# Cross-attention phase: how the router's base rows and token ranks are computed

**Trace summary.** The page is one execution under the profiler, slowest core; times in us unless marked ns, Lnnn a source line. Parts: engine busy times, 40 slices in busy tenths (PEclk is TensorE's granted clock), DMA queues, the critical chain, the costliest instruction groups (busy, mean ns, idle before and its releaser), DMA issues. The chain is left out here.

```text
span 2165.8 us, 34295 instructions
## 1 busy us (share of the span) xinstructions
PE 1954.0 (90%) x10249; PEld 1450.7 (67%) x10249; DVE 1286.0 (59%) x3621; ACT 983.9 (45%) x2471; POOL 951.5 (44%) x1900
## 2 busy tenths in 40 slices
PE   4699999999999999999999999768999999788898
PEld 3577677667667667757757767438888888655443
DVE  5476476467567557557647646327888888735401
ACT  2455355445446436536535636327565655223210
POOL 2354454454454455455454435427555656220000
PEclk9799999999999999999999999879887878579999
DMA  5612111111211211121121121030123212140000
GB/s 201 245 59 88 61 67 60 70 69 59 89 69 59 80 66 72 60 79 59 71 88 59 50 72 65 10 95 28 36 78 123 70 53 64 69 181 1 0 1 19
DMA packets 60098, 154.08 MB, mean 71 GB/s; under 512 B 11347, under 2 KB 12371, under 8 KB 51336
## 3 DMA queue, kind: packets, MB, share of 16 engines
q1 hardware_dynamic: 59272, 149.78, 19.8%
q0 software_dynamic: 640, 2.10, 0.3%
HBM read 125.64 MB, written 26.21 MB: 70 GB/s over the span
## 5 line engine op out<-in xcount | busy, mean ns | idle before, releaser
L479 POOL TENSOR_TENSOR units<-units,fixed 128x1 f32<-128x1 f32 (+1 forms) x384 | 232.8, 606 | 644.4 <-ACT probs L544 644.3
L544 ACT ACTIVATE probs<-probs,units 128x512 f32<-128x512 f32 (+3 forms) x512 | 284.9, 557 | 492.2 <-DVE units L654 492.2
L662 DVE TENSOR_TENSOR pt_lo<-pt_bank,pt_hi 128x512 fp32r<-128x512 f32 (+2 forms) x384 | 223.0, 599 | 182.6 <-ACT pt_hi L554 181.8
L484 POOL TENSOR_SCALAR probs<-probs,units 128x512 f32<-128x512 f32 (+3 forms) x512 | 276.7, 547 | 0.0
L786 PE MATMUL pt_bank<-ident,probs 128*128 128x128 f32 x1280 | 189.5, 286 | 61.3 <-POOL probs L484 57.3
L654 DVE CUSTOM_DVE_ANT_0 probs<-s_bank,bias 128x512 f32<-128x512 f32 (+3 forms) x512 | 227.1, 487 | 13.3 <-issue 13.1
L761 PE MATMUL pj_bank<-ht_hi,wqk 128*128 128x512 f32 x512 | 221.0, 432 | 9.7 <-DMA wqk<-wqk_split 8.0
L843 PE MATMUL pj_bank<-w_o,o_t 128*128 128x512 f32 x512 | 225.7, 592 | 1.4 <-DVE o_t L667 1.4
L762 PE MATMUL pj_bank<-ht_hi,wqk 128*128 128x512 f32 x512 | 207.5, 405 | 0.0
L763 PE MATMUL pj_bank<-ht_lo,wqk 128*128 128x512 f32 x512 | 207.3, 405 | 0.0
L786 PEld LDWEIGHTS pt_bank<-ident,probs 128*128 128x128 f32 x1280 | 139.6, 143 | 97.5 <-issue 61.5
(11 more groups left out here) (258 smaller groups left out, 3916.8 us busy)
## 6 DMA issues: line engine op xcount, KB each, us to landing
wqk<-wqk_split SPq DMA_DIRECT2D x63, 1024.0 KB, 4.9
xt<-x SPq DMA_DIRECT2D x36, 256.0 KB, 2.9
xb<-in_x SPq DMA_DIRECT2D x8, 1024.0 KB, 7.1
wqk_split<-w_stage SPq DMA_DIRECT2D x16, 512.0 KB, 6.0
xr<-in_x SPq DMA_DIRECT2D x32, 256.0 KB, 4.4
x<-xr SPq DMA_DIRECT2D x32, 256.0 KB, 2.1
am<-in_L_ffn_attention_mask SPq DMA_DIRECT2D x8, 1024.0 KB, 5.2
out<-x SPq DMA_DIRECT2D x32, 256.0 KB, 2.1
```

Source lines behind the costliest of these rows:

```text
L479: nc.gpsimd.tensor_tensor(rden[:, slot, 0:k], den[:, slot, 0:k], minus[:, 0:k], ALU.pow).then_inc(rden_ready, 1)
L484: ins = nc.gpsimd.tensor_scalar(probs[:, slot, c0:c0 + nk], probs[:, slot, c0:c0 + nk], rden[:, slot, k:k + 1], 1.0, ALU.mult, ALU.mult)
L544: ins = nc.scalar.activation(probs[:, slot, c0:c0 + nk], probs[:, slot, c0:c0 + nk], ACT.Exp, bias=nmax[:, slot, k:k + 1], scale=-1.0, acc ...
L662: nc.vector.tensor_tensor(dst, src, hi.bitcast(F32), ALU.subtract).then_inc(pt_taken, 1)
```

**Timings so far.**

| what | value |
|---|---|
| runs | 2170.39, 2175.17, 2175.69 us; median 2175.17 us |
| profiled execution | 2167.51 us, span 2165.8 us |
| TensorE, VectorE, ScalarE, GpSimd busy | 90%, 59%, 45%, 44% of the span |
| mean granted TensorE clock | 0.928 of full speed |

**Computes.**

```python
x = x + _L0_attn_ref(_layernorm(x), ...)
x = x + _L0_xattn_ref(ctx_1024, ctx_1024, _layernorm(x), mask, Wq, Wk, Wv)
x = x + _L0_ffn_ref(_layernorm(x), ...)

def _L0_ffn_ref(x, ...):
    weights = (x @ router_w)[..., 0] + router_b[0]
    k = int(CAP * s)
    topv, topi = jax.lax.top_k(weights, k)
    thr = topv[:, -1]
    sel_mask = (weights > thr[:, None]).astype(x.dtype)
    kc = k - 1
    sel_idx = jnp.sort(topi[:, :kc], axis=1)
    ...
    out = jnp.zeros_like(x).at[bidx, sel_idx].set(proc)
    return out + x * (1.0 - sel_mask)[..., None]
```

**Patch.**

`base` moves from VectorE to ScalarE. Instead of x2 + stay * xl2, from two arrays, it is x2 * (1 + stay * rs) + stay * nb, with rs and nb the scale and bias of the layer norm, so a scale and a bias per row are worked out first (`keep`). The scales of the second norm are kept for two batches instead of one.

The ranks lose the third of their passes per tile (scores at or above the token's own). The second pass multiplies equality by a weight of 1 for tokens that are not earlier and 1024 for earlier ones, and stores both counts in one sum; `pick` separates them with a rounding constant. `pick` has five small operations before the selection instead of two, and four behind `picked`. The array `before` becomes bf16.

```diff
@@ -903,6 +903,8 @@
 
 KEEP = 64
 NSEL = B * KEEP
+ROUNDING = 1.5 * 2.0 ** 23
+EARLIER = 1024.0
 SLOTS = 2 * TT
 
 
@@ -1006,15 +1008,16 @@
         xl2 = sb("xl2", [P, 2, TT, D])
         row_s = sb("x_row_s", [P, S])
         junk = sb("x_junk", [P, S], BF16)
-        before = sb("x_before", [P, S + P * (TT - 1)], I8)
+        before = sb("x_before", [P, S + P * (TT - 1)], BF16)
         slots = sb("slots", [P, KEEP])
         bn, mv = sb("x_bn", [P, 2, TT, 6]), sb("x_mv", [P, 2, TT, 2])
         half, minus, eps_ln = (sb(n, [P, TT]) for n in ("x_half", "x_minus", "x_eps"))
         idle_v, at_start = sb("idle_v", [P, 2]), sb("at_start", [P, 2 * TT])
-        scales = sb("scales", [P, 2, 3, TT])
+        scales = sb("scales", [P, 3, 3, TT])
+        keep = sb("keep", [P, 2, TT])
         RS, NM, NB = range(3)
         info = sb("info", [P, 2, TT, 3])
-        cnt = sb("x_cnt", [P, 3, TT])
+        cnt = sb("x_cnt", [P, 4, TT])
         stay = sb("stay", [P, TT])
         sel = sb("sel", [P, TT, KEEP])
 
@@ -1025,6 +1028,7 @@
         base_out = [[sem(f"base_out{p}{t}") for t in range(TT)] for p in range(2)]
         cx_in, am_in, pos_in, const_in, later_in = (
             sem(n) for n in ("cx_in", "am_in", "pos_in", "x_const_in", "later_in"))
+        keep_ready = sem("keep_ready")
         w_in, made, pool_step, dve_step = sem("w_in"), sem("x_made"), sem("x_pool_step"), sem("x_dve_step")
         wq_turned, wq_copied = sem("wq_turned"), sem("wq_copied")
         stats_ready, scales_ready, scales2_ready, xl_ready, turned, t_copied = (
@@ -1163,7 +1167,7 @@
             done = Tally(pool_step)
             nc.gpsimd.memset(w_bd[:, :, :], 0.0).then_inc(made, 1)
             done.mark(nc.gpsimd.memset(ident[:, :], 0.0))
-            done.mark(nc.gpsimd.memset(before[:, :], 1.0))
+            done.mark(nc.gpsimd.memset(before[:, :], EARLIER))
             for tile, value in ((half, -0.5), (minus, -1.0), (eps_ln, EPS_LN)):
                 nc.gpsimd.memset(tile[:, :], value).then_inc(made, 1)
             nc.gpsimd.memset(qk_bd[:, :, :, :, :], 0.0).then_inc(made, 1)
@@ -1175,7 +1179,7 @@
             done.wait(pl)
             nc.gpsimd.affine_select(out=ident[:, :], in_=ident[:, :], compare_op=ALU.not_equal, fill=1.0, base=0,
                                     pattern=[[-1, P]], channel_multiplier=1).then_inc(made, 1)
-            nc.gpsimd.affine_select(out=before[:, :], in_=before[:, :], compare_op=ALU.is_gt, fill=0.0,
+            nc.gpsimd.affine_select(out=before[:, :], in_=before[:, :], compare_op=ALU.is_gt, fill=1.0,
                                     base=P * (TT - 1), pattern=[[-1, S + P * (TT - 1)]],
                                     channel_multiplier=1).then_inc(made, 1)
             pl.wait_ge(made, N_MADE)
@@ -1184,9 +1188,9 @@
                 done.mark(ins)
                 done.wait(pl)
 
-            def scale(r, tiles, ready):
-
-                rs, nm, nb = (scales[:, r, k, tiles] for k in (RS, NM, NB))
+            def scale(r, to, tiles, ready):
+
+                rs, nm, nb = (scales[:, to, k, tiles] for k in (RS, NM, NB))
                 step(nc.gpsimd.tensor_tensor(rs, mv[:, r, tiles, 1], eps_ln[:, tiles], ALU.add))
                 step(nc.gpsimd.tensor_tensor(rs, rs, half[:, tiles], ALU.pow))
                 step(nc.gpsimd.tensor_tensor(nm, minus[:, tiles], mv[:, r, tiles, 0], ALU.mult))
@@ -1195,7 +1199,7 @@
             def work(kind, i, n):
                 if kind == "stats":
                     pl.wait_ge(stats_ready, n.count(1, 1))
-                    scale(0, slice(0, TT), scales_ready)
+                    scale(0, 0, slice(0, TT), scales_ready)
                 if kind == "e_take":
 
                     pl.wait_ge(fill_ready, n.count(HALVES, i + 1))
@@ -1212,7 +1216,7 @@
                                             att[:, i % 2].rearrange("p h d -> p (h d)"), ALU.add).then_inc(x2_ready, 1)
                 if kind == "norm":
                     pl.wait_ge(stats2_ready, n.count(TT, i + 1))
-                    scale(1, slice(i, i + 1), scales2_ready)
+                    scale(1, 1 + n.par, slice(i, i + 1), scales2_ready)
 
             run(work, pl, done, 2 * 3 * (1 + TT))
 
@@ -1272,8 +1276,14 @@
 
 
                     nc.scalar.activation(xl2[:, n.par, i, :], x2[:, n.par, i, :], ACT.Identity,
-                                         bias=scales[:, 1, NB, i:i + 1], scale=scales[:, 1, RS, i:i + 1]
+                                         bias=scales[:, 1 + n.par, NB, i:i + 1],
+                                         scale=scales[:, 1 + n.par, RS, i:i + 1]
                                          ).then_inc(xl2_ready, 1)
+
+                if kind == "base":
+                    act.wait_ge(keep_ready, n.count(1, 1))
+                    nc.scalar.activation(x2[:, n.par, i, :], x2[:, n.par, i, :], ACT.Identity,
+                                         bias=keep[:, 1, i:i + 1], scale=keep[:, 0, i:i + 1]).then_inc(base_ready, 1)
 
             run(work, act)
 
@@ -1360,17 +1370,24 @@
                                                  accum_out=cnt[:, 0, i:i + 1]))
                     step(nc.vector.scalar_tensor_tensor(junk[:, :], row_s[:, :], w, before[:, y0:y0 + S],
                                                         ALU.is_equal, ALU.mult, accum_out=cnt[:, 1, i:i + 1]))
-                    step(nc.vector.tensor_scalar(junk[:, :], row_s[:, :], w, None, ALU.is_ge, ALU.add,
-                                                 accum_out=cnt[:, 2, i:i + 1]))
                 if kind == "pick":
-                    step(nc.vector.tensor_tensor(cnt[:, 0, :], cnt[:, 0, :], cnt[:, 1, :], ALU.add))
-
-                    step(nc.vector.tensor_scalar(stay[:, :], cnt[:, 2, :], KEEP - 0.5, None, ALU.is_gt))
+                    above, level, earlier, least = (cnt[:, k, :] for k in range(4))
+                    step(nc.vector.tensor_scalar(earlier, level, 1 / EARLIER, -0.25, ALU.mult, ALU.add))
+                    step(nc.vector.tensor_scalar(earlier, earlier, ROUNDING, None, ALU.add))
+                    step(nc.vector.tensor_scalar(earlier, earlier, -ROUNDING, None, ALU.add))
+                    done.mark(nc.vector.scalar_tensor_tensor(least, earlier, 1 - EARLIER, level, ALU.mult, ALU.add))
+                    step(nc.vector.tensor_tensor(earlier, earlier, above, ALU.add))
+                    step(nc.vector.tensor_tensor(least, least, above, ALU.add))
                     for t in range(TT):
-                        ins = nc.vector.tensor_scalar(sel[:, t, :], slots[:, :], cnt[:, 0, t:t + 1], None, ALU.is_equal)
+                        ins = nc.vector.tensor_scalar(sel[:, t, :], slots[:, :], cnt[:, 2, t:t + 1], None, ALU.is_equal)
                     ins.then_inc(sel_ready, 1)
                     dv.wait_ge(sel_ready, n.count(1, 1))
                     nc.vector.tensor_scalar(picked[:, :, batch], sel[:, :, :], 1.0, None, ALU.mult)
+                    wait(dv, base_ready, n.count(TT, 0))
+                    step(nc.vector.tensor_scalar(stay[:, :], least, KEEP - 0.5, None, ALU.is_gt))
+                    done.mark(nc.vector.tensor_tensor(keep[:, 1, :], stay[:, :], scales[:, 1 + n.par, NB, :], ALU.mult))
+                    step(nc.vector.tensor_tensor(keep[:, 0, :], stay[:, :], scales[:, 1 + n.par, RS, :], ALU.mult))
+                    nc.vector.tensor_scalar(keep[:, 0, :], keep[:, 0, :], 1.0, None, ALU.add).then_inc(keep_ready, 1)
                 if kind == "xs_take":
                     dv.wait_ge(xs_ready, n.count(1, 1))
                     nc.vector.tensor_scalar(xsel_t[:, :, batch],
@@ -1383,15 +1400,11 @@
                     nc.vector.tensor_scalar(mask_rows[:, :, batch],
                                             r_bank[0][:, 0:TT * KEEP].rearrange("p (c s) -> p c s", c=TT), 1.0, None,
                                             ALU.mult).then_inc(a1_copied, 1)
-                if kind == "base":
-                    rows = x2[:, n.par, i, :]
-                    nc.vector.scalar_tensor_tensor(rows, xl2[:, n.par, i, :], stay[:, i:i + 1], rows, ALU.mult,
-                                                   ALU.add).then_inc(base_ready, 1)
 
 
             for k, at_one in enumerate((*base_out[0], *base_out[1])):
                 nc.vector.memset(at_start[:, k:k + 1], 0.0).then_inc(at_one, 1)
-            run(work, dv, done, 2 * (TT + HALVES + TT + TT + 1 + 3 * TT + 2))
+            run(work, dv, done, 2 * (TT + HALVES + TT + TT + 1 + 2 * TT + 9))
 
         @block.tensor
         def _(pe):
```

More of the change, by code:

```diff
@@ L1493 @@
 TURN_PARTS = (6.28125, 1.93500518798828125e-3, 3.0199159795074593e-7)
-ROUNDING = 1.5 * 2.0 ** 23
 HALF_TURN = float(np.nextafter(np.float32(np.pi), np.float32(0)))
```

**Estimate beforehand.** VectorE (slot 0) and TensorE (around slot 3) were taken to set the pace in turn. 19 us over seven batches plus 2 us tail, less 2 us ScalarE delays: 2175 - 19 = 2156 us, range 2136 to 2173.

**Outcome.** Change in run time: -0.49%.

| | before | after |
|---|---|---|
| median of 14 runs each | 2172.58 us | 2160.84 us |
| lowest, highest | 2166.16, 2177.19 us | 2156.77, 2172.82 us |
| profiled execution | 2167.51 us | 2167.66 us |

The ratio is 0.9951, with a 95% interval of 0.9937 to 0.9966: 0.5% faster, 11.7 us by the medians. The two profiled executions took the same time, so their spans can't be compared as they stand; the profile before is one of its faster runs, the profile after one of its slower.

A forecast was written before the change was run, and what follows sets the result against it.

The forecast's parts named there:

- The rank passes lie on the path in slots 0 and 1: Cross phase, slots 0 and 1: VectorE's ranks hold back masking; four passes a batch removed, about 3.3 us with read-outs.
- Moving the base rows gains little, since TensorE and then ScalarE fill those slots: Around slot 3, TensorE full for 5.50 us: little gained of 3.6 us; two passes bring ScalarE to about 5 us.
- The 2 us that the forecast took off for delays on ScalarE: Whole kernel: 2 us deducted from about 21 us of expected saving, for delays on ScalarE.
- The longer pick takes back in slot 2 what the rank gives there: Slot 2: the longer pick precedes masking and cancels the rank's gain; about seven small operations add 1.6 us a batch.
- The saving is 2.7 us in each of seven batches: Cross phase, seven batches: about 2.7 us saved in each, 19 us together.
- A slower kernel would come of the base passes on ScalarE and a new gap from the longer pick, with TensorE at 0.50 for longer: Cross phase: delayed probability copies, slot 2 gap, one more slow slot; about 3 us times seven, 2195 us; slower chance 0.08.
- If TensorE stayed at the full clock through slots 1 to 3, the whole 42 us would be saved: Slots 1 to 3: shorter TensorE idling in slot 0 might keep full clock, saving all 42 us VectorE sheds.
- the 5.3 us a batch of the forecast: Cross phase, VectorE: work shed per batch, about 5.3 us, 42 us over eight batches; not all on the path.
- The tail saves 2 us: Tail after the last batch: three rank passes a tile run with nothing beside them; 2 us saved.

**Why the prediction was right, and which of its steps were wrong.**

The kernel was forecast at 2156 us (2136 to 2173), faster; it took 2160.84 us, in the range, with 11.7 us saved of the 19 forecast. That it landed there is in part luck: the tail saved more than forecast, the loop less, and these errors have opposite signs. It also started from 2175 us, the median of three runs, where fourteen give 2172.58.

**The main cause.** The time was saved by the third rank pass, which stood on VectorE's path where the next masking waits for it. In the two steps that hold the rank passes of the first three tiles VectorE gave 1.6 and 0.8 us a batch, one pass of 0.8 us for each tile. With the third pass left out alone (and the two counts separated in the pick) the ratio to before was 0.9962, with the base rows' move to ScalarE alone 0.9983, with both 0.9951.

- *The rank passes lie on the path in slots 0 and 1*: right. The steps between maskings that hold them fell from 8.8 to 7.2 and from 6.8 to 6.0 us.
- *Moving the base rows gains little, since TensorE and then ScalarE fill those slots*: right in size, and only half right in its reason. In the first of these steps TensorE was busy throughout, but VectorE set the length: the step fell from 5.37 to 4.05 us without the base passes, and TensorE was then busy for as little as 3.20 us of it. In the kernel with both changes that paid only for the longer pick. With the base rows moved alone, the five steps from the pick on together took 30.1 us, as before: what had been VectorE's time became TensorE's. Beside the ranks' change the move gave 0.8 to 1.0 us in batches with a short full step (30.5 us became 29.5 to 29.8). The 2 us that the forecast took off for delays on ScalarE can't be told apart in these runs.
- *The longer pick takes back in slot 2 what the rank gives there*: mis-sized. The pick was put at seven added operations of 0.24 us; it has eight more. The step with the pick grew by 1.31 us although a rank pass of 0.8 us went, so the added work cost 2.1 us. About 0.9 us of that is a wait, at the first small operation, on 128x4 numbers: it took 1.06 us in all six batches of the loop and 0.17 us in the tail. In one of them it ended at 1759.86 us, with GpSimd's operation on `e` (1758.17 to 1759.84). The Trainium skill, "SBUF — State Buffer", section "SBUF: two separate sides", says that VectorE, for some of its operations, and GpSimd hold one pair of ports in turn, each for a whole instruction; these times agree. Before the change, the third rank pass ran beside GpSimd's operation at its usual 0.75 us, and the small operation behind it took only 0.26 us. With the separation of the counts left out, the wait moved to the selection (1.57 us for four operations in place of 0.74), the step took 6.92 us instead of 7.87 and the kernel 2150.22 us, a ratio of 0.9897.
- *The saving is 2.7 us in each of seven batches*: the step that failed. The loop ranks six batches. One step, from the fourth to the fifth masking of a batch, is filled by TensorE. In three of the batches the clock was back at 1.00 in it, and the saving was 2.4 to 2.6 us. In the other three it took 6.4 to 8.5 us, at clocks of 0.51 to 0.55, instead of 4.5 to 5.7 us, and the batches lost 1.7, gained 0.7 and lost 1.2 us. Over the six batches that step alone took 34.7 us against 28.2 before, 6.5 us more.
- *A slower kernel would come of the base passes on ScalarE and a new gap from the longer pick, with TensorE at 0.50 for longer*: TensorE at 0.50 came, in three of six batches, but not by that way. With the base rows still on VectorE such a step took 6.5 to 7.2 us in three batches. With the pick made shorter, and the wait for the masking behind it gone, it still took 8.3 us; the wait of 1.54 us for ScalarE, which the pick doesn't set, was left.
- *If TensorE stayed at the full clock through slots 1 to 3, the whole 42 us would be saved*: wrong in size. With transposes that nothing reads put into TensorE's gaps behind the ranks and at the pick, it did stay at 1.00 in the last batch, and the six steps from that batch's first masking took 34.8 us against 36.4 before; with the 1.6 us of the step ahead of them that is 3.2 us, and not the 5.3 us a batch of the forecast.
- *The tail saves 2 us*: mis-sized. From the last masking to the last selection, where no attention work is left, 49.3 us became 44.8: 4.5 us, since two batches are ranked there and not one.

**Where the missing gain went.** Before, TensorE's clock fell behind the ranks: in one batch it was granted 0.50 of full speed, 1.2 GHz, from 1741 to 1764 us, in steps whose length VectorE sets, and was back at 0.98 when TensorE's full step came. One of these steps took 5.37 us at every clock from 0.50 to 0.65, so such a stretch cost next to nothing. After, the gaps behind the ranks are shorter. In three of six batches the clock is still high when the pick comes, or high again; TensorE idles there (in one batch for 1.54 and 1.04 us), and the low stretch lies over the one step where TensorE is the limit. In the other three it falls earlier, as before, and the step is short.

Three runs show it. With work that nothing reads put on TensorE behind the ranks alone, the clock came to the pick at 0.92 or more in every batch, the step was long in five batches of six and the kernel lost its whole gain (ratio 1.0007). With such work in the two waits at the pick alone, no such step was over 4.9 us and the kernel took 2153.31 us (0.9920). With both, that step was short in every batch, and the kernel took 2163.81 us (0.9969), for it also had two long waits of TensorE at the turns of its loop, of which one was 9.76 us. The Trainium skill, "TensorE: Matmul & The Clock Gate", section "What's actually happening", says that the low rate is the default and that activity lifts it. The clocks agree in direction: of the cross phase some 111 us were at 0.50 in the changed kernel, worked out from the lengths and clocks of the steps, 80 us with the work behind the ranks, and 35 us with it at all five places. The 95% interval of the ratio of the kernel filled at the pick (0.9901 to 0.9939) just touches that of the changed kernel (0.9937 to 0.9966), so the timings alone bound this loss loosely; the steps' lengths show it.

**Why the two profiles are equally long.** The profile after was already 6.8 us late at the first masking of the second batch, behind work that the change hardly touches: 3.1 us at the first masking of all, and 3.8 us in the first batch, which took 37.5 us against 33.7, again with a stretch at low clock. This isn't the change's doing: with the base rows moved alone and with the ranks' change alone the first batch took 37.0 us, and with the separation left out, where both changes are in, 33.7 us. From there to the last selection the kernel gained 7.5 us (3.0 us between maskings, 4.5 us in the tail). The medians of 14 runs, not the pair of profiles, give the size of the effect.

**What to carry to other kernels.**

Cut VectorE's work where a step's length is VectorE's, and look at each such step by a ruler that both kernels share; work taken from a step that TensorE fills buys nothing. Where TensorE's clock falls in a kernel, ask where the low stretch lies: in steps that another engine sets it is nearly free, and a change that shortens one gap can push the fall into a step that TensorE sets. Ask also what an operation that you remove was hiding: here a pass that ran beside GpSimd went, and the tiny operation that came in its place waited for GpSimd, 1.06 us instead of 0.17; when that one went too, the next one waited.

**What was not expected of the hardware.**

- Less time at low clock was not faster. From the lengths and clocks of the steps between maskings, the kernel filled behind the ranks spent about 80 us of the cross phase at 0.50, the one before 114 us and the changed one 111 us, and it took 2171.79 us against 2172.58 and 2160.84 us (in the six batches with ranks alone, the low clock took 72, 106 and 89 us): where the low clock lay decided, not how long it lasted.
- Filling TensorE's gaps with useless transposes seems to have made the changed kernel faster (0.9920 against 0.9951; the intervals just touch) and, at other places, slower (1.0007).
- Two executions of the same first batch, in kernels that do the same there, took 33.7 and 37.5 us, with granted clocks of 0.84 and 0.52 between the fourth and the fifth masking. A good part of the 16 us between the fastest and slowest run of the changed kernel may be of this kind; no run separates it.
